# Attention kernel: score tiles in stretches of two and three, small products beside large ones

## The diff under test

The stretches of score tiles become a list: 28 per batch, 20 of two tiles and 8 of three. Four value products move behind the longer stretches. The items between are laid out anew: vg shares its gap with a value product, vt with q1, p with o3, and o0 and o1 stand in a row at tile 31 (o0 stood at tile 7). vg moves to the ring of four, o1 (except in the last batch) to the ring of three. The five VectorE operations of the gate get slots of their own among the row maxima, and the transposed matrix M2 is padded with zeros to 128 columns.

```diff
 SLOT = {
...
-    "residual": 10.2, "q0": -53, "qe0": -51.4, "qs0": -46.5, "qw0": -44, "uk": -49, "uke": -47.4, "ks": -44.2,
-    "kd": -41.6, "vg": -45, "vge": -44.3, "q1": -41, "qe1": -39.4, "qs1": -38.2, "qw1": -35.6,
-    "vt": -37, "vte": -36.4, "gate": -34.8, "mask": -32.6, "mkd": -31.4,
+    "residual": 10.2, "q0": -54.5, "qe0": -53.4, "qs0": -46.5, "qw0": -44, "uk": -49, "uke": -47.4, "ks": -44.2,
+    "kd": -41.6, "vg": -46.9, "vge": -46.3, "q1": -43.5, "qe1": -42.3, "qs1": -38.2, "qw1": -35.6,
+    "vt": -43.4, "vte": -41.3, "gate0": -36.2, "gate1": -35.2, "gate2": -34.2, "gate3": -33.2, "gate4": -32.7,
+    "mask": -32.2, "mkd": -31.4,
...
-    "smax": -20.4, "sexp": -18.8, "ssum": -17.4, "snorm": -16.2, "p": -13, "pte": -12.4, "a": -5, "mm": -4.4,
+    "smax": -20.4, "sexp": -18.8, "ssum": -17.4, "snorm": -16.2, "p": -11.4, "pte": -10.8, "a": -5, "mm": -4.4,
...
-    "d2": 39, "dexp2": 39.6, "d3": 47, "dexp3": 47.6, "guard1": 53.7, "dlog1": 60.2, "radd1": 61.6,
-    "o0": 135, "fo0": 135.6, "o1": 159, "fo1": 159.6, "st0": 163.2, "o2": 163, "fo2": 163.6, "o3": 183,
-    "fo3": 183.6, "st1": 188.6,
+    "d2": 27, "dexp2": 27.6, "d3": 47, "dexp3": 47.6, "guard1": 53.7, "dlog1": 60.2, "radd1": 61.6,
+    "o0": 159, "fo0": 159.6, "o1": 159.1, "fo1": 160.6, "st0": 163.2, "o2": 163.3, "fo2": 164.6, "o3": 180.5,
+    "fo3": 181.6, "st1": 188.6,
 }
...
+STRETCH = (0, 2, 4, 7, 10, 12, 14, 16, 18, 21, 24, 26, 28, 30, 32, 34, 37, 40, 42, 44, 46, 48, 50, 53, 56, 58, 60, 62)
+PV_AT = {2: 3, 5: 3.5, 9: 3.5, 13: 3.5}
...
+    def stretch(n):
+        k = n % 64
+        first = max(m for m in STRETCH if m <= k) if n < NT else k - k % 4
+        return n - k + first + 0.02 * (k - first)
+
     for n in range(NT + LB):
-        put("ab", n - n % 2 + 0.02 * (n % 2) if n < NT else n - n % 4 + 0.02 * (n % 4), n)
+        put("ab", stretch(n), n)
...
-        put("pv", 4 * (v + LV + (v + LV >= NT // 4)) + 1, v)
+        k = v + LV + (v + LV >= NT // 4)
+        put("pv", 4 * k + (PV_AT.get(k % 16, 1) if k < NT // 4 else 1), v)
...
-        M2 = sb("M2", [128, 2, 2, H], F16)
+        M2 = sb("M2", [128, 128], F16)
...
+            "a": lambda b: (S("mm"), b + 1), "vg": lambda b: (S("vge"), b + 1), "rg": lambda b: (S("two"), 2), "bs": lambda b: (S("scl"), 1),
...
+            "o1": lambda b: (S("fo"), 4 * b + 2), "o3": lambda b: (S("fo"), 4 * b + 4),
...
+        def ringO(t, b):
+            return 2 if (t, b) == (3, NB - 1) or t == 1 and b < NB - 1 else 1
...
-                if (b := due("gate", n)) is not None:
+                if (b := due("gate0", n)) is not None:
                     w.wait_ge(S("gt"), b + 1)
                     e.tensor_reduce(gmx[:, :], G[:, :, :], AX, ALU.max).then_inc(S("g0"))
+
+                if (b := due("gate1", n)) is not None:
                     w.wait_ge(S("g0"), b + 1)
...
```

## The computation

```
xn = layernorm(x)                                   # 16 x 512 x 256
q  = (xn Wq + bq) / 4 ; k, v = split(xn Wkv + bkv)  # 16 heads of q, one of k and v
attn = softmax(q k^T) v ; a = attn Wo + bo
gate = one_hot(argmax(xn w_gate))                   # one of 6 experts
tokens = A B ; s = softmax(xn tokens^T / 16)
delta = ((s[1:] (tokens wt_w^T + wt_b)[1:]) + xn) wd_w^T + wd_b, times scale
out = x + a + xn + log(sum_e gate_e exp(delta_e))
```

## Baseline

| | before |
|---|---|
| time, median of 3 | 893.94 us (892.45 to 893.95) |
| profiled execution, its span | 893.1 us, 891.3 us |
| mean granted TensorE clock | 0.973 of full |
| busy: TensorE / VectorE / ScalarE / GpSimd | 837.5 / 770.9 / 687.0 / 566.8 us |
| share of the span | 94% / 86% / 77% / 64% |
| row maxima on VectorE (L850) | 1024 of 681 ns, 650.0 us |
| exponents on ScalarE (L658) | 1002 of 605 ns, 556.5 us |
| the two forms of score tiles on TensorE (L358, L363) | 1024 of 388 ns and 1002 of 385 ns |
| value products (L376) | 2048 of 607 ns, 273.9 us |

### Its profile

The page is one execution under the profiler, slowest core; times in us unless marked ns, Lnnn a source line. Parts: engine busy times, 40 slices in busy tenths (PEclk is TensorE's granted clock), DMA queues, the critical chain, the costliest instruction groups (busy, mean ns, idle before and its releaser), DMA issues.

```text
span 891.3 us, 18198 instructions
## 1 busy us (share of the span) xinstructions
PE 837.5 (94%) x6038; PEld 276.6 (31%) x6038; DVE 770.9 (86%) x1488; ACT 687.0 (77%) x1386; POOL 566.8 (64%) x754
## 2 busy tenths in 40 slices
PE   6679999999999999999999999999999999999987
PEld 4333223332323332332323233232333333232213
DVE  7688898989989898998989899898989899898926
ACT  2226888888888888888888878888887888888883
POOL 2874677676667767666677766667775766646321
PEclk7688999999999999999999999999999999999989
DMA  4413243634433443534444453443435345241112
GB/s 118 116 41 66 68 101 86 131 86 127 102 97 86 121 107 97 126 93 107 91 109 107 104 120 86 120 98 91 113 97 120 86 119 112 62 105 62 63 52 71
DMA packets 125076, 86.09 MB, mean 97 GB/s; under 512 B 57143, under 2 KB 109112, under 8 KB 124984
## 3 DMA queue, kind: packets, MB, share of 16 engines
q1 hardware_dynamic: 124504, 84.56, 38.5%
q10 hardware_dynamic: 480, 0.36, 0.1%
HBM read 39.30 MB, written 33.54 MB: 82 GB/s over the span
## 4 chain that ended last, share of the span: by engine, by line
PE 76%; DVE 14%; issue 4%; POOL 3%; ACT 2%; DMA 1%; DVEq 0%; POOLq 0%
PE pO L376 24%; PE pA L358 18%; PE pB L363 8%; DVE M L850 8%; PE pA L499 5%; PE pA L446 5%; PE pA L518 4%; PE pA L501 3%; PE pA L435 3%; PE pA L471 2%; PE pA L486 2%; ACT P L658 2%; DVE st L778 1%; PE pB L479 1%; DVE RL L863 1%
## 5 line engine op out<-in xcount | busy, mean ns | idle before, releaser
L850 DVE TENSOR_REDUCE M<-pA 128x1 f32<-128x512 f32 x1024 | 650.0, 681 | 80.3 <-PE pA L358 79.0
L658 ACT ACTIVATE P<-pB 128x512 f32<-128x512 f32 x1002 | 556.5, 605 | 124.8 <-PE pB L363 120.5
L358 PE MATMUL pA<-K,Q 48*128 48x512 f16 x1024 | 320.3, 388 | 27.0 <-DVE M L850 15.0
L363 PE MATMUL pB<-Q,K 50*128 50x512 f16 x1002 | 314.0, 385 | 0.3 <-DVE M L850 0.2
L376 PE MATMUL pO<-P,VK 128*32 128x512 f32 x2048 | 273.9, 607 | 2.0 <-ACT OTr L664 1.1
L358 PEld LDWEIGHTS pA<-K,Q 48*128 48x128 f16 x1024 | 67.8, 94 | 337.7 <-DVE M L850 273.7
L1005 POOL TENSOR_TENSOR Rs<-Rs,Cz 128x512 f32<-128x512 f32 x32 | 40.7, 1272 | 51.1 <-ACT Cz L646 49.0
L376 PEld LDWEIGHTS pO<-P,VK 128*32 128x32 f32 x2048 | 40.6, 108 | 96.7 <-issue 56.8
L998 POOL TENSOR_SCALAR Cz<-Cx 128x512 f32<-128x512 f32 x32 | 62.1, 1941 | 11.5 <-ACT Cx L640 11.5
L363 PEld LDWEIGHTS pB<-Q,K 50*128 50x128 f16 x1002 | 64.1, 94 | 7.4 <-ACT P L658 5.5
L963 POOL CAST Qp<-qf 128x512 f16<-128x512 f32 x31 | 18.9, 610 | 66.4 <-ACT qf L607 66.3
(11 more groups left out here) (170 smaller groups left out, 897.5 us busy)
## 6 DMA issues: line engine op xcount, KB each, us to landing
o_parts<-OTr SPq DMA_DIRECT2D x62, 256.0 KB, 2.2
X<-in_x SPq DMA_DIRECT2D x16, 512.0 KB, 3.9
q_pieces<-Qp SPq DMA_DIRECT2D x64, 128.0 KB
out<-OUT SPq DMA_DIRECT2D x32, 256.0 KB, 3.4
Op<-o_parts SPq DMA_DIRECT2D x31, 256.0 KB
Rb<-l_parts SPq DMA_DIRECT2D x31, 256.0 KB
Q<-q_pieces SPq DMA_DIRECT2D x30, 256.0 KB, 4.7
Q<-q_pieces SPq DMA_DIRECT2D x34, 128.0 KB, 4.6
```

The source lines that it names most:

```text
L358: e.matmul(bank1("ab", t)[:, :], Q16[r:r + 48, b % 3, h, 128 * s:128 * s + 128], K16[r:r + 48, b % 3, :], start=True, stop=True).then_inc( ...
L363: e.matmul(bankB(t)[:, :], K16[r:r + 50, b % 3, 128 * i:128 * i + 128], Q16[r:r + 50, b % 3, :, 32 * hh:32 * hh + 32], start=True, stop=Tr ...
L658: e.activation(P[:, u % PR, :], bankB(u + LB)[:, :], ACT.Exp, scale=alpha).then_inc(S("e"))
L850: e.tensor_reduce(M[:, t // 32 % 2, t % 2, t % 32 // 2:t % 32 // 2 + 1], bank1("ab", t)[:, :], AX, ALU.max, negate=True).then_inc(S("mx"))
```

## Timing with the edit

The kernel now needs 0.85% more time.

The changed kernel takes 901.87 us (median of 4 runs, 900.83 to 903.14) against 893.95 us before: 1.0085 times as long, with an interval of 1.0073 to 1.0098. It is 0.85% slower; 883 us was forecast, and 895 us was the upper end of the range. The profiled execution took 902.73 us, with a span of 900.9 us.

The account below looks back on a forecast made before the run. The prediction took TensorE, busy for 94% of the span, to bound the kernel. Its terms summed as 894 - 5 (fewer stretches) - 13 (idle time returned) + 7 (bank waits) = 883 us, range 871 to 895.

Parts of the forecast that it names:

- The forecast of faster, 883 us: Whole kernel: 883 us against 894 before, range 871 to 895; faster given a chance of 0.79.
- the third term: VectorE freeing banks after stretches of three, and the second output product holding an exponent bank: an estimated 7 us lost.
- Fewer stretches (0.08 us each): Score tiles on TensorE: tiles inside a stretch take 0.23 us, the last 0.31; 0.32 us per batch saved, 5 us in all.
- Small products beside large ones: Idle time before score tiles, 27.0 us: pairing small products with large ones and splitting VectorE's gate chain returns half, 13 us.
- Waits of stretches of three: Score tiles wanting three of four banks at once while VectorE reduces: four or five waits of 0.1 to 0.2 us per batch.
- The strongest way to slower: Each batch's 8 stretches of three wait 0.4 us for their last bank, 3.2 us against 2.0 gained; near 908 us.

## Review

### Why the prediction was wrong

**The outcome and its cause.** The change made the kernel 0.85% slower (901.87 against 893.95 us). One wait did it: TensorE stands idle for 1.93 us in each of 14 batches, 27.0 us in all, before the third tile of the stretch 21 to 23. That tile needs the PSUM bank, one of a ring of three, that the small transposition vt has filled just ahead of the stretch, and ScalarE copies vt out only behind two exponents and one evacuation: the last of its two copies ends 2.16 us after the second tile began, the third tile begins at 2.31 us. In three batches TensorE's clock fell to half behind the wait, which cost 4.4 us more. With these two copies moved one to two tiles earlier, and nothing else changed, the kernel takes 873.84 us, 2.4% less than before. Without the wait, the rest of the change is a gain of 2.4%.

**The forecast of faster, 883 us.** It summed three terms: 5 us from fewer stretches, 13 us from small products beside large ones, and 7 us lost to VectorE and its banks. The sum failed at the third term: against 7 us forecast, this one wait, which it had put at nothing, took 27.0 us, and the half clock behind it 4.4. The prediction asked which banks stretches of three need, but only for the ring of four and its reader VectorE (and, in the ring of three, for the output product o1). It left out that vt, moved to directly ahead of a stretch of three, occupies one of three banks, and that the third tile is then the one that gets it back. The diff moves both vt's transposition and its copies, and they could be read against each other there: vt at tile 20.6, the copies at 22.7, behind the exponent of tile 22. The trace of the kernel before has the durations of what stands between, two exponents and an evacuation.

**Fewer stretches (0.08 us each).** Right. An undisturbed stretch of three took 0.76 us in the changed kernel (407.07 to 407.83), 0.77 had been worked out. Four stretches fewer per batch are worth 0.32 us.

**Small products beside large ones.** Here 13 us of the 27.0 us of idle time ahead of the score tiles of form A were to come back, from VectorE. The part ended by VectorE did fall: 15.0 us before, 3.3 us in the changed kernel, 3.2 us in the kernel with the earlier copies. But waits for ScalarE took its place in part, so that with the earlier copies 18.6 us of idle time are left, 8.4 us less. The list of waits of that kernel has (total us, times, longest us):

```profile
PE pB L524 <- ACT P L674: 4.0, 15, 0.3
...
PE pA L374 <- DVE M L874: 3.2, 11, 0.4
PE pA L374 <- ACT MT L668: 3.0, 15, 0.2
PE pA L374 <- ACT PT L649: 2.9, 13, 0.2
```

Measured from start to start, the score tiles of one batch of that kernel, each stretch up to the next item, take 18.87 us, before 18.86: what the merged stretches save (0.32 us) new waits eat. The time from the start of each other item to what follows it fell from 32.58 to 31.11 us, and this is the whole drop of a batch from 51.44 to 49.98 us. Of it 0.48 us is idle time for VectorE that stood behind vt and behind the output row at tile 7 in the kernel before:

```profile
416.34 0.33 PE L464 MATMUL pB<-idf,VGs 128*128 128x128 f32 x1
416.92 0.37 PE L358 MATMUL pA<-K,Q 48*128 48x512 f16 x1 [0.25 <-DVE M L850]
...
420.33 0.39 PE L358 MATMUL pA<-K,Q 48*128 48x512 f16 x1 [0.23 <-DVE M L850]
```

The other 1.0 us lies in items that now stand side by side. The first of a pair costs less than where score tiles follow it: a query product 1.31 us instead of 1.40, an output row 0.67 instead of 0.76. The small one behind it costs less than it did alone between score tiles: vg 0.45 us instead of 0.58, p 0.53 instead of 0.67, and vt 0.20 instead of 0.58, of which 0.25 was the wait above. How much of this is the pairing itself, and how much are waits too short for the list, was not separated.

**Waits of stretches of three.** Their price was set too low, and by the wrong ring. With the earlier copies, so without the long wait behind vt, the stretches of three still cost some 1.4 us per batch above 0.76 us each (7 us in all, 0.44 per batch, had been estimated for these and for the second output product together). Only 3.2 us of idle time of that whole run are ended directly by VectorE; behind the transposition mt the third tile waits 0.20 us for its copy on ScalarE, behind p 0.22 us, and each time the bank is one of the ring of three. These two are the mechanism of vt again, with a reader that stands earlier; which waits make up the rest was not separated.

**The strongest way to slower.** It was put as 0.4 us of waiting for VectorE in each of 8 stretches of three, 3.2 us per batch against at most 2.0 gained, near 908 us (16 batches of 1.2 us more than 894 are 913). The direction came true, the place did not: one stretch of eight waits 1.93 us, and for ScalarE. Moving a value product ahead of that third tile (888.78 us) shows that length as such is not at fault: the idle fell to 0.93 us, and the three tiles behind it, a stretch of three as well, ran without a gap.

**Why ScalarE's place matters so much.** The runs show ScalarE working strictly in the order of its program: with the copies one place earlier the wait shrank from 1.93 to 0.78 us, just by the 1.14 us of the two instructions passed. The Trainium skill, "PSUM — Partial Sum Buffer", section "Engine vs sequencer instructions", says that the queues of ScalarE, VectorE and GpSimd are strictly first in, first out, and that matmuls start in program order. By both rules the traces agree: the copies, 0.22 and 0.21 us long, did not pass the exponents although their input had been ready since 418.7 us, and TensorE did not start the value product behind tile 23, which needed nothing from that bank: moved ahead of tile 23, the same product began 0.31 us behind tile 22, with no wait.

### What to carry to other kernels

When an order is changed, write down for each ring of banks who takes each bank next and where that bank's last reader stands in the order of its own engine; a ring of three with a foreign item ahead of a stretch of three leaves no bank spare. A reader of 0.2 us belongs directly behind the first work item after its input is ready, not behind work that depends on the tile ahead of the one waiting. And judge a bundled change after its longest new wait has been taken out: here one number of the plan separated 0.85% slower from 2.4% faster.

### What the runs showed of the hardware that was not expected

TensorE's granted clock fell to half, from 2.4 to 1.2 GHz, three times in the steady part of the changed kernel's trace, each time shortly behind the wait of 1.93 us. Three stretches of that trace, up to the end of such a wait, behind it, and further on (window and its length in us; busy us and count of TensorE's matmuls, its weight loads, VectorE, ScalarE, GpSimd; granted clock, DMA share, GB/s):

```profile
519.00:524.58 5.58, 3.65 (x49) 1.37 (x38) 4.41 (x8) 4.81 (x11) 3.56 (x6) 1.00 0.10 12
524.58:529.50 4.92, 4.92 (x26) 0.72 (x26) 2.64 (x6) 1.77 (x4) 1.10 (x1) 0.65 0.41 129
529.50:535.00 5.50, 5.50 (x46) 2.66 (x48) 5.47 (x18) 4.64 (x11) 2.04 (x8) 1.00 0.33 115
```

The timeline of TensorE shows a value product at either level:

```profile
524.90 1.07 PE L392 MATMUL pO<-P,VK 128*32 128x512 f32 x8
525.90 0.60 PE L374 MATMUL pA<-K,Q 48*128 48x512 f16 x1
...
526.87 1.93 PE L392 MATMUL pO<-P,VK 128*32 128x512 f32 x8
```

The clock was still whole when work resumed at 524.58 us; from 525.90 us on the matmuls are slow, and the eight of the value product take 1.93 us instead of 1.07. The batch with it took 53.16 us instead of 51.71. Eleven of the fourteen waits had no such fall behind them, although all last 1.93 us, and none came in the steady parts of the traces with waits of 0.78 us, 0.93 us or none. So the fall follows the long wait, but not every time; what picks the three was not tried. It added 4.4 us to 27.0 us of idle time. The Trainium skill, "TensorE: Matmul & The Clock Gate", section "A second HAM failure mode: psum-queue depth-cycling", tells of a kernel in which short idle times between groups of matmuls, while banks are cycled, let the clock go back and forth between full and half. This trace agrees in kind: each of its three steady-part falls is behind a wait for a bank, at a cost of about 1.45 us.
